# A mixer and a feed-forward stage joined into one block, with a new order of steps in the mixer's turns

### Which function is being tuned?

```python
mod = (_silu(L0_c) @ L0_wmod).reshape(2, 6, 1, -1)
sa, ca, ga, sb, cb, gb = (mod[:, i] for i in range(6))      # ga, gb: magnitude at least 0.25
h = _layernorm(x) * (1 + ca) + sa
x = x + ga * mixer(h)          # W_in, conv of 4 taps, silu, state-space scan, gate by silu(z), rms norm, W_out
h = _layernorm(x) * (1 + cb) + sb
gate = _silu(h @ Wg.T); up = h @ Wu.T                       # W = (wq - 128) * scale, 1,408 hidden
x = x + gb * ((gate * up) @ Wd.T)
```

### What does the change do?

The two blocks become one, so no barrier stands between the stages. The feed-forward weights take W_in's place in SBUF and are loaded in turn 15, after its last product with W_in. The feed-forward's turns are now 256 + 256 tokens and then 512 seven times. The projections, silu and hidden tiles of the first 256 tokens are interleaved with the drain's steps; their layer norm is done in turn 15 as that of a next block. Two chunks of weights are widened in turns 6 and 11 in place of the last ones. In turns 1 to 15 the steps stand in a new order on TensorE, VectorE, ScalarE and GpSimd; turn 0 keeps its order. The layer norm of the feed-forward is now in place.

```diff
 # storage: W_gate, W_up, W_down now lie over W_in_high, W_in_low and the first mixer tiles
 class FeedForward:
+    TURNS = [(0, 0, 256), (0, 256, 256)] + \
+            [(b, t, 512) for t in range(0, 2048, 512) for b in (1, 0) if (b, t) != (0, 0)]
 # sync, in turn N - 1, in place of load_wq(n, 1)
+                        a_wait(sp, a_filled, n, ("z", 3), 1)
+                        sp.wait_ge(wq_out, NWQ * 16)
+                        ff.load_weights(sp)
...
 # tensor, turn
                 scores_G(n, u, b)
-                y_off(u, b, 0, 0)
                 project_zdt(n, 0)
-                transpose_x(n, u, b, 0)
+                y_off(u, b, 0, 0)
                 project_zdt(n, 1)
+                transpose_x(n, u, b, 0)
+                y_off(u, b, 0, 1)
                 transpose_B(n, u, b, 0)
-                y_off(u, b, 0, 1)
...
                 states(n, u, 0, 0)
                 project_tile(n, 4)
+                transpose_x(n, u, b, 1)
                 states(n, u, 0, 1)
-                transpose_x(n, u, b, 1)
...
                 project_tile(n, 6)
-                cumulate(n)
-                y_diag(n, u, 1, 0)
                 transpose_g(n, u, 0)
                 project_tile(n, 7)
+                y_diag(n, u, 1, 0)
+                cumulate(n)
                 project_tile(n, 8)
                 project_out(n, u, 0)
-                y_off(u, b, 1, 1)
-                y_diag(n, u, 1, 1)
                 project_tile(n, 9)
+                y_off(u, b, 1, 1)
+                turn_flag(n)
+                y_diag(n, u, 1, 1)
                 project_z(n, 0)
                 states(n, u, 1, 0)
                 project_z(n, 1)
-                states(n, u, 1, 1)
                 transpose_g(n, u, 1)
                 project_z(n, 2)
-                project_z(n, 3)
                 transpose_ln(after(n), n)
+                states(n, u, 1, 1)
+                project_z(n, 3)
                 project_out(n, u, 1)
 # vector, turn: the last third
+                diff(n, 0, 0)
                 conv(n, b, 9)
-                tails(n, b)
-                diff(n, 0, 0)
                 diff(n, 0, 1)
                 diff(n, 1, 0)
-                diff(n, 1, 1)
+                measure_second(n)
                 split_h(after(n), n, 0)
+                tails(n, b)
                 split_h(after(n), n, 1)
-                measure(n, 1)
+                diff(n, 1, 1)
+                read_state(u, b, 1, 1)
 # scalar, turn: silu of tiles 0 to 3 now before evac_tile 6, of tile 4 before evac_tile 8
...
 # tensor, the drain
+        def drain(project):
+            y_off(u, b, 0, 0)
+            scores_G(n, u, b)
+            wait(pe, split, N, 2 * NC, 2 * NC)
+            project(0, 0)
...
+            y_diag(n, u, 0, 0)
+            y_off(u, b, 0, 1)
+            project(0, 1)
+            y_diag(n, u, 0, 1)
+            transpose_B(n, u, b, 0)
+            project(0, 2)
+            project(0, 3)
+            states(n, u, 0, 0)
+            project(0, 4)
+            states(n, u, 0, 1)
+            transpose_x(n, u, b, 1)
+            project(0, 5)
...
+            project_out(n, u, 0)
+            y_off(u, b, 1, 1)
+            y_diag(n, u, 1, 1)
+            project(0, 6)
+            project(0, 7)
+            project(0, 8)
+            transpose_g(n, u, 1)
+            project(0, 9)
+            project(0, 10)
+            project_out(n, u, 1)
```

More of the change, by code:

```diff
@@ L322, in mixer_stage @@
     Z = DI - ZQ
[L323 to L361, removed]
-            if n == 0:
[L364 to L453, removed]
-                if has_own(n):
[L456 to L470, removed]
@@ new lines, in mixer_stage @@
+    tail_step, diff_done, G_masked, M_done, Xdec_done = (
+        sem(s) for s in ("tail_step", "diff_done", "G_masked", "M_done", "Xdec_done"))
+    yoff_read, ydiag_read, S_step = sem("yoff_read"), sem("ydiag_read"), sem("S_step")
+    rstd_step, XD_done, y_summed, gate_z, gated, rs_step, out_step = (
+        sem(s) for s in ("rstd_step", "XD_done", "y_summed", "gate_z", "gated", "rs_step", "out_step"))
+    accs, tps = A.psum[0:2], A.psum[2:4]
+    small, yoff, ydiag, state = A.psum[4:8]
+    x_d, x1_d = T.x, T.x1
@@ new lines, in a_slot, with a_wait, t_slot @@
+    def a_slot(n, key):
+        if n == 0:
+            return [k for k in A_ORDER if k[0] != "out"].index(key), 0
+        order = A_ORDER if n != N else [k for k in A_ORDER if k[0] == "out"]
+        return order.index(key), -2
+    def a_wait(eng, sem_, n, key, back):
+        r, off = a_slot(n, key)
+        wait(eng, sem_, n, A_USES, off + r + back)
+        return accs[r % 2] if n != N else state
+    def t_slot(n, key):
+        if n == -1:
+            return key[1], 0, 0
+        if n == 0:
+            return key[1], 2, 0
+        order = T_ORDER if n != N else [k for k in T_ORDER if k[0] != "ln" and k != ("x", 1, 2)]
+        return order.index(key), -8, n
@@ new lines, in t_wait, with turns, has_own, wq_chunk @@
+    def t_wait(eng, sem_, n, key, back):
+        r, off, m = t_slot(n, key)
+        wait(eng, sem_, m, T_USES, off + r + back)
+        return tps[(r + off) % 2 if n != N else 0]
+    block = ctx.enter_context(nc.Block())
+    def turns(prologue, first, turn):
+        prologue()
+        first()
+        for n in range(1, N):
+            turn(n, n % 2)
+    def has_own(n):
+        return n != N
+    NWQ = T.wq.shape[0] // P
+    EXTRA = (6, 11)
+    assert NWQ == 2 * N + 1
+    def wq_chunk(n, s):
+        return 2 * n + s + sum(n >= e for e in EXTRA)
@@ new lines, in wq_rows, with has_before, has_next, _ @@
+    def wq_rows(t, q):
+        return t[q * P:(q + 1) * P, :]
+    def has_before(n):
+        return n != 0
+    def has_next(n):
+        return n != N
+    @block.sync
+    def _(sp):
+        def rows(t, b, n, c):
+            return t[b][bass.ds(start_token(n, SC) + c * P, P), :]
+        def load_x(n, b):
+            if n != 0:
+                r, off, m = t_slot(-1 if n == 1 else before(before(n)), ("ln", 1))
+                wait(sp, t_filled, m, T_USES, off + r + 1)
+            for c in range(NC):
+                if n == N:
+                    sp.wait_ge(x1_out[c], 16)
+                sp.dma_start(A.xl[c][:], rows(x_d, b, n, c) if n != N else rows(x1_d, 0, 0, c)) \
+                    .then_inc(x_in[c], 16)
+        def prologue():
+            setup.sync(sp, lambda: load_x(0, 0))
+        def load_wq(n, s):
+            q = wq_chunk(n, s)
+            wait(sp, measured, q, 2, 0)
+            wait(sp, wq_out, q, 16, 0)
+            sp.dma_start(A.wst[:].bitcast(I32), wq_rows(T.wq, q)).then_inc(wq_in, 16)
+        def store_wq(n, s):
+            q = wq_chunk(n, s)
+            wait(sp, widened, q, 1, 1)
+            sp.dma_start(wq_rows(T.wf, q), A.wst[:]).then_inc(wq_out, 16)
+        def load_resid(u, b, c):
+            if c:
+                wait(sp, x1_out[0], u, 16, 16)
+            else:
+                wait(sp, x1_out[NC - 1], u, 16, 0)
+            if u == 0 and c == 0:
+                sp.wait_ge(setup.wout_low, KI // 2)
+            sp.dma_start(A.xr[:], rows(x_d, 1 - b, u, c)).then_inc(resid_in, 16)
+        def turn(n, b):
+            u = before(n)
+            if n in EXTRA:
+                load_wq(n, -1)
+            if has_next(n):
+                load_x(after(n), 1 - b)
+            if has_before(n):
+                load_resid(u, b, 0)
+            if n in EXTRA:
+                store_wq(n, -1)
+            if has_own(n):
+                load_wq(n, 0)
+                wait(sp, sums_step, n, 3, 3)
+                for c in range(NC):
+                    wait(sp, cs_in[c], u, 16, 16)
+                sp.dma_start(T.cs_d.rearrange("c h l -> (c h) l"), A.csT[:]).then_inc(cs_out, 16)
+                wait(sp, cs_out, n, 16, 16)
+            if n == 0:
+                sp.wait_ge(setup.cols_done, 6)
+            for c in range(NC):
+                if has_own(n):
+                    wait(sp, ydiag_done, u, 2 * NC, 2 * (c + 1))
+                    sp.dma_start(A.L[c][:].rearrange("p h l -> p (h l)"),
+                                 T.cs_d[c].rearrange("h l -> (h l)").rearrange("(a x) -> a x", a=1)
+                                 .broadcast_to([P, H * P])).then_inc(cs_in[c], 16)
@@ L548, in _ @@
-        @block.scalar
-        def _(act):
-            def evac_ln(n, b, turn_n):
-                for j in range(2):
-                    ps = t_wait(act, t_filled, turn_n, ("ln", j), 1)
-                    if j == 0 and turn_n != -1:
-                        wait(act, sq_done, before(turn_n), NC, NC)
+                    else:
+                        a_wait(sp, a_filled, n, ("z", 3), 1)
+                        sp.wait_ge(wq_out, NWQ * 16)
+                        ff.load_weights(sp)
+                if has_before(n):
+                    wait(sp, out_step, u, 2 * NC, 2 * (c + 1))
+                    sp.dma_start(rows(x1_d, 1 - b, u, c), A.xr[:]).then_inc(x1_out[c], 16)
+                    if c == 0:
```

(285 more changed lines are left out.)

1774 lines of the change are left out of this document (892 added, 882 removed).

### Where does the old version spend its time?

How to read it: one execution, slowest core, us unless ns; L and a number is a source line. 1 busy time by engine, 2 the same in 40 slices (tenths; PEclk the granted TensorE clock), 3 DMA queues, 4 the chain that set the end, 5 groups by cost and what they waited for, 6 DMA issues and landing times. The chain is left out here.

```text
span 1633.8 us, 23088 instructions
## 1 busy us (share of the span) xinstructions
PE 1510.4 (92%) x8289; PEld 1233.7 (76%) x8289; DVE 1206.1 (74%) x2556; ACT 623.8 (38%) x1208; POOL 306.5 (19%) x344
## 2 busy tenths in 40 slices
PE   4989999999999999999999999766999999999998
PEld 4977877777777777877777777535888888888887
DVE  3688998998998998998999998734454554643632
ACT  3346455555554554554564564311120111211210
POOL 1302311221221221221121121220111111011011
PEclk9789999999999999999999999877999999999999
DMA  7322222222222122122122122126012012021010
GB/s 252 109 94 78 72 85 79 72 85 78 72 84 79 69 88 78 62 94 79 40 90 88 57 79 75 55 77 238 14 65 78 13 65 78 5 74 52 26 52 27
DMA packets 61412, 124.84 MB, mean 76 GB/s; under 512 B 13296, under 2 KB 15984, under 8 KB 56816
## 3 DMA queue, kind: packets, MB, share of 16 engines
q1 hardware_dynamic: 55632, 114.68, 19.9%
q10 hardware_dynamic: 5664, 8.65, 1.5%
HBM read 97.62 MB, written 25.69 MB: 75 GB/s over the span
## 5 line engine op out<-in xcount | busy, mean ns | idle before, releaser
L780 DVE SCALAR_TENSOR_TENSOR xBC<-conv_in,wconv,xBC 128x256 f32<-128x256 f32 x480 | 230.7, 484 | 12.7 <-ACT xBC L577 1.3
L1369 ACT ACTIVATE silu_gate<-bank,sgate 128x512 f32<-128x512 f32 x88 | 60.5, 688 | 383.3 <-PE bank L1488 383.3
L1423 DVE SCALAR_TENSOR_TENSOR hidden<-bank,sup,silu_gate 128x512 f32<-128x512 f32 x88 | 66.0, 750 | 147.7 <-PE bank L1488 147.7
L576 ACT ACTIVATE conv_in<-bank 128x256 f32<-128x256 f32 x160 | 61.4, 384 | 238.9 <-PE bank L1062 238.9
L1147 PEld LDWEIGHTS bank<-X,decay 128*128 128x128 f32 x1024 | 122.4, 194 | 30.5 <-DVE decay L867 18.9
L1488 PE MATMUL bank<-ff_h_high,W_gate 128*128 128x512 f32 x352 | 141.5, 402 | 2.4 <-DVE ff_h_low L1411 2.4
L1147 PE MATMUL bank<-X,decay 128*128 128x64 f32 x1024 | 125.6, 276 | 16.3 <-DVE X_D L909 16.3
L1488 PE MATMUL bank<-ff_h_low,W_gate 128*128 128x512 f32 x352 | 140.1, 398 | 0.0
L1520 PE MATMUL bank<-W_down,hidden_high 128*128 128x512 f32 x352 | 139.5, 396 | 0.0
L1520 PE MATMUL bank<-W_down,hidden_low 128*128 128x512 f32 x352 | 139.5, 396 | 0.0
L1488 PE MATMUL bank<-ff_h_high,W_up 128*128 128x512 f32 x352 | 139.5, 396 | 0.0
(11 more groups left out here) (170 smaller groups left out, 3300.5 us busy)
## 6 DMA issues: line engine op xcount, KB each, us to landing
decay<-sums_scratch SPq DMA_DIRECT2D x32, 1024.0 KB, 4.8
wq_rows<-wqT SPq DMA_DIRECT2D x33, 256.0 KB, 4.3
widened_scratch<-wq_rows SPq DMA_DIRECT2D x33, 256.0 KB, 2.3
x_tile<-x SPq DMA_DIRECT2D x32, 256.0 KB, 3.2
x_resid<-x SPq DMA_DIRECT2D x32, 256.0 KB, 2.8
x_scratch<-x_resid SPq DMA_DIRECT2D x32, 256.0 KB, 2.0
ff_x_tile<-x_scratch SPq DMA_DIRECT2D x32, 256.0 KB, 4.1
ff_x_resid<-x_scratch SPq DMA_DIRECT2D x32, 256.0 KB, 4.7
```

Source lines behind the costliest of these rows:

```text
L576: nc.scalar.activation(A.raw[:, m, 3:3 + SC], ps[:, 0:SC], ACT.Copy)
L780: nc.vector.scalar_tensor_tensor(A.xc[b][:, m, :], A.raw[:, m, j:j + SC], A.wconv[:, m, j:j + 1], A.xc[b][:, m, :], ALU.mult, ALU.add).the ...
L1369: nc.scalar.activation(B.sg[m % 2][:], gates[m % 2][:], ACT.Silu, scale=T.sgate[:, m:m + 1]) \
L1423: nc.vector.scalar_tensor_tensor(B.hid[m % 2][:], ups[m % 2][:], T.sup[:, m:m + 1], B.sg[m % 2][:], ALU.mult, ALU.mult).then_inc(hid_step, 1)
```

### How long did it take before?

| what | us |
|---|---|
| time before, median of 3 runs (lowest, highest) | 1635.58 (1635.34, 1636.09) |
| the profiled execution's own time | 1635.6 |
| its span in the profile | 1633.8 |
| TensorE busy | 1510.4 (92%) |
| VectorE busy | 1206.1 (74%) |
| ScalarE busy | 623.8 (38%) |
| GpSimd busy | 306.5 (19%) |

### Faster or slower?

Faster: a run takes 6.6% less time than it did.

| what | before | after |
|---|---|---|
| median time, us | 1635.46 | 1528.25 (1526.18 to 1529.76) |
| ratio, 95% interval | 1 | 0.9345 (0.9328 to 0.9361) |
| span in the profile, us | 1633.8 | 1526.6 |
| TensorE busy | 1510.4 (92%) | 1476.9 (97%) |
| VectorE busy | 1206.1 (74%) | 1200.0 (79%) |

The change takes 107 us off. The first view is the table of windows for two steady mixer turns of the kernel before. Its columns are the window, its length, then the busy time (and the number of instructions) of TensorE, of its weight loads, of VectorE, ScalarE and GpSimd, the granted TensorE clock, and the DMA share and rate.

The account below looks back on a forecast made before the run. The prediction took TensorE and VectorE to share the limit in the mixer's turns. From 1635.6 us it subtracted 27 us for the turns' new order and 43 us at the boundary, giving about 1565 us, range 1543 to 1594 us.

Parts of the forecast that it names:

- what the mixer's turns would give: Mixer turns: the new order saves 1.8 us in each of 15 turns, 27 us.
- what the feed-forward would give: Drain and feed-forward: 553 us against 599, 46 us saved, less 3 us for turn 15's added layer norm.
- The slack of a mixer turn: Steady 62.5 us mixer turn: TensorE waits 3.9 us for VectorE; at most 3 to 4 us winnable, half taken.
- The fear that ScalarE's moved silu steps would make TensorE wait in every turn: Every turn: TensorE waits for VectorE through ScalarE, 3.5 us or more, ending near 1645 us; chance of slower 0.04.
- The new layer norm in turn 15: Turn 15: normalising a next block there as well costs 3 us.
- The drain: Drain after turn 15: about 21 us of projections fill its dependency waits, so it takes 58 us, not 54.6.
- The gap of 31 us behind the drain: Between drain and feed-forward: 31 us of barrier, flag, weight load and layer norm go away.
- The feed-forward behind the drain: After the drain: 11 us down products, 3 us waits, 32 us other 256 tokens, 7 x 64 = 449 us.

### Why the direction was right and the time lay below the range

The forecast was 1565 us (1543 to 1594), the time is 1528.25 us. Two terms of the sum were too small: what the mixer's turns would give, by some 21 us at the end of turn 15 (989.5 us, where the sum had 1034.9 - 27 + 3 = 1010.9), and what the feed-forward would give, by 16 us. The 107 us have two main causes and a smaller one. The new order of the mixer's turns, taken on all engines together, gives 48.7 us: with the old order put back in turns 1 to 15 and all else kept, the kernel took 1576.97 us. The joined drain, with the feed-forward's first projections in it and no barrier, flag, weight load and layer norm behind it, gives about 45 us: 1635.3 - 1577.0 = 58.4 us separate the kernel before from that one, and 13.6 us of these belong to the third cause, the place of the feed-forward's tiles, which shows alone as 1621.74 us when only unused tiles are added to the kernel before. That the 13.6 us are the same in the joined kernel, as the 45 us need, is assumed.

- **The slack of a mixer turn was read rightly, and its yield was not.** The prediction found 3.9 us of TensorE's waits in each turn of 62.5 us and said that no order could win more than 3 to 4 us. That held. Then it took half, 1.8 us, without a row that says half. The turn fell to 59.3 us, by 3.2 us: no wait for VectorE is left in it. By the end of turn 15 that made 45 us instead of 27 us (with the old order put back it ended at 1034.7 us, with the new one at 989.5 us), and the drain behind it became 3 us shorter. This is the largest error of the sum. TensorE has 58.3 us of work in a turn and VectorE 57.5 us, so 59.3 us leaves 1 us to the longer of the two.
- **The fear that ScalarE's moved silu steps would make TensorE wait in every turn did not come true**: 1.0 us of idle time is left in a turn. Partial orders did bring waits. With TensorE's new order alone, and the old order on the other three engines, the kernel took 1649.99 us, 73 us more than with the old order on all four: TensorE waited 3.06 us in every turn for VectorE's split of h. With TensorE's old order alone it took 1608.19 us. In each of these two kernels VectorE also takes one step earlier, because TensorE's list needs it. So the gain belongs neither to TensorE's list nor to the other three alone; the lists fit each other. VectorE's, ScalarE's and GpSimd's lists were not changed one by one.
- **The new layer norm in turn 15 was priced too high.** The prediction took 3 us off for it. Turn 15 took 62.5 us in the joined program with the old order, and 60.7 us in the kernel before, which has no such layer norm there: 1.8 us, with one chunk of weights less to widen.
- **The drain was forecast at 58 us and took 58.4 us, but only half for the reason given.** The prediction said that the 21 us of projections for the first 256 tokens would fill the drain's waits. Moved behind the drain, they made the kernel 20.5 us slower, 1548.74 us. But filled waits are only 9 us of that: TensorE's idle time in the drain was 14.6 us without them and 5.3 us with them. The other 11 us are a shorter busy time, as far as busy times tell (no run held the clock fixed): behind the drain the projections took 21.4 us, but with their 175 matmuls in it the drain kept TensorE busy for 53.1 us, only 10.3 us more than the 42.8 us without them. The granted clock was 0.73 in the mean in the drain without them (between the two levels of 1.2 and 2.4 GHz, with TensorE waiting in between), and 1.00, the upper level, in the drain with them. The Trainium skill, in "TensorE: Matmul & The Clock Gate", Part 1, says that the throttled clock is the default and activity releases it; the two drains agree. The forecast had no term for the clock, so it is in part luck that the number came out right.
- **The gap of 31 us behind the drain went away as forecast**: its flag, weight load and layer norm no longer stand between the stages. The weights landed while the drain ran, at 151 GB/s in the mean against 34 GB/s before, and no product of the drain waited for one.
- **The feed-forward behind the drain was forecast at 495 us and took 478.7 us.** 64 us for each of the seven turns of 512 tokens was a share of 513 us that held the slow start and the end of the kernel, and it took the matmul's own time as fixed. A steady turn was 63.45 us before and is 61.65 us now, since its products start every 227 ns instead of 234. The prediction had no term for that. It is worth 13.6 us, as measured in the kernel before with its feed-forward tiles moved by unused tiles and nothing else changed.

### What carries over to other kernels?

When two engines are each nearly full in a loop, add up the work of each in one turn. The larger sum is the floor for any order, and a better one may come close: here 58.3 us of work, 62.5 us before and 59.3 us after. Change the lists that depend on each other together, since TensorE's list alone, or the other three alone, made the turn longer here. Fill a drain full of waits with independent products of the next stage: 21 us of them cost 1 us here, and about half of that gain came with a higher granted clock. And when tiles move, look at the mean time of one matmul of the same shape before and after, for it may have changed although nobody meant it to.

### What did the runs show of the hardware?

- The places of a matmul's two operands in SBUF change its time. With fp32r operands of 128x128 and 128x512, products started every 226.7 to 227.4 ns in the mean where the stationary and the moving tile began at the same place within 512 bytes, and every 233.4 ns in the mean (235.7 and 231.1 in turn) where they began 64 bytes apart within 128. In the kernel before, where they began 32 bytes apart within 128, it was 234.2 ns for the down products. The places are worked out from the sizes of the tiles in the order in which the program makes them, each size taken as rounded up to 32 bytes; the traces show no addresses. Which power of two counts was not tried beyond that: the mixer's product with W_out, whose operands start 128 bytes apart within 512 in the kernel after, stays at 232 to 234 ns, but other work runs beside it there. Why the places matter is open.
- The Trainium skill, in "TensorE: Matmul & The Clock Gate", "Wait — 56ns, not 53.3ns?", gives the time from start to start as the columns divided by 2.4 GHz plus about 2.5 ns, 215.7 ns for 512 columns. The fp32r products of the feed-forward did not reach that at a granted clock of 1.00: their best mean was 226.7 ns. That section names neither the number type nor the tiles' places, and for these products the measurement decides.
